# Four batch rows instead of two in the loop body of a fused attention kernel

**Profile.** How to read it: one execution, slowest core, us unless ns; L and a number is a source line. 1 busy time by engine, 2 the same in 40 slices (tenths; PEclk the granted TensorE clock), 3 DMA queues, 4 the chain that set the end, 5 groups by cost and what they waited for, 6 DMA issues and landing times.

```text
span 1029.3 us, 27039 instructions
## 1 busy us (share of the span) xinstructions
PE 903.5 (88%) x7495; PEld 637.8 (62%) x7495; DVE 765.0 (74%) x3072; ACT 699.9 (68%) x1540; POOL 692.7 (67%) x839
## 2 busy tenths in 40 slices
PE   2768999989989898998989898998989899899985
PEld 2656666656656565666657566665656566566653
DVE  3448888868778686877868687886868778688762
ACT  3335787867857576875758677675868767577673
POOL 7003888876858587785868678585868858588850
PEclk8867999999989898998989899898989989899997
DMA  5636555555535454552545455354545535455400
GB/s 189 214 83 144 135 125 124 126 119 119 123 79 129 92 124 111 128 124 69 129 102 124 100 129 128 74 124 103 124 95 129 129 77 123 109 124 115 99 8 11
DMA packets 84776, 116.18 MB, mean 113 GB/s; under 512 B 30852, under 2 KB 34500, under 8 KB 83908
## 3 DMA queue, kind: packets, MB, share of 16 engines
q1 hardware_dynamic: 84680, 115.25, 47.6%
HBM read 9.09 MB, written 4.26 MB: 13 GB/s over the span
## 4 chain that ended last, share of the span: by engine, by line
PE 71%; issue 10%; DVE 8%; ACT 5%; SPq 2%; DMA 2%; DVEq 1%; ACTq 0%; POOL 0%; POOLq 0%
PE m_bank L901 18%; PE o_bank L936 15%; PE s_bank L919 14%; PE l_bank L949 6%; PE b_bank L1002 5%; DVE unused L724 3%; PE a_bank L981 3%; PE b_bank L1021 3%; ACT log_sum L576 2%; ACT probs L536 2%; PE a_bank L970 2%; PE a_bank L971 2%; DVE nm_parts L738 2%; SPq L404 1%; PE b_bank L1012 1%
## 5 line engine op out<-in xcount | busy, mean ns | idle before, releaser
L724 DVE CUSTOM_DVE_ANT_0 unused<-m_bank,causal 128x512 bf16<-128x512 f32 (+3 forms) x1024 | 457.2, 484 | 127.6 <-PE m_bank L901 105.7
L536 ACT ACTIVATE probs<-s_bank 128x512 f32<-128x512 f32 x640 | 370.4, 597 | 101.6 <-PE s_bank L919 98.4
L462 POOL TENSOR_SCALAR_AFFINE_SELECT probs<-probs 128x640 f32<-128x640 f32 (+2 forms) x384 | 173.0, 482 | 281.2 <-ACT probs L536 280.9
L901 PE MATMUL m_bank<-stack 98*128 98x512 f32 (+3 forms) x1024 | 313.8, 369 | 26.7 <-DVE row_max L724 18.1
L919 PE MATMUL s_bank<-stack 100*128 100x512 f32 (+3 forms) x1024 | 279.1, 335 | 20.4 <-ACT probs L536 20.3
L901 PEld LDWEIGHTS m_bank<-stack 98*128 98x128 f32 x1024 | 181.8, 198 | 172.8 <-DVE row_max L724 76.8
L343 POOL TENSOR_TENSOR tail<-probs 128x768 f32<-128x768 f32 x124 | 227.1, 1832 | 10.3
L919 PEld LDWEIGHTS s_bank<-stack 100*128 100x128 f32 x1024 | 189.6, 197 | 45.4 <-issue 18.2
L936 PE MATMUL o_bank<-probs,values 128*32 128x512 f32 (+3 forms) x2048 | 197.7, 460 | 2.1 <-DVE mixed L767 2.1
L346 POOL TENSOR_TENSOR tail<-tail,probs 128x512 f32<-128x512 f32 x124 | 159.0, 1282 | 9.7
L349 POOL TENSOR_TENSOR tail<-tail,probs 128x256 f32<-128x256 f32 x124 | 90.7, 731 | 9.7
(11 more groups left out here) (104 smaller groups left out, 1146.6 us busy)
## 6 DMA issues: line engine op xcount, KB each, us to landing
stack<-nat SPq DMA_DIRECT2D x768, 128.0 KB, 2.3
stack<-codes_scratch SPq DMA_DIRECT2D x3, 2048.0 KB, 9.7
out_dram<-out_sb SPq DMA_DIRECT2D x32, 128.0 KB, 2.2
probs<-codes_scratch SPq DMA_DIRECT2D x4, 256.0 KB, 6.7
probs<-codes_scratch SPq DMA_DIRECT2D x1, 1024.0 KB, 11.8
stack<-nm_rows SPq DMA_DIRECT2D x64, 16.0 KB
probs<-in_L_attn_Wq_dram SPq DMA_DIRECT2D x2, 64.0 KB, 4.4
probs<-in_L_attn_Wk_dram SPq DMA_DIRECT2D x2, 64.0 KB, 3.7
```

The costliest lines, as they stand in the source:

```text
L462: ins = pool.affine_select(out=part, in_=part, compare_op=ALU.is_ge, fill=0.0, base=0, pattern=[[0, width], [1, P]], channel_multiplier=-1)
L536: act.activation(probs[:, g, half, k, :], s_bank[idx % 2][:], ACT.Exp).then_inc(exp_done, 1)
L724: ins = dve.tensor_tensor_reduce(out=unused[:, r % 2, col:col + extent * P], in0=src[:, col:col + extent * P], in1=causal[:, SEQ - extent ...
L901: ins = pe.matmul(dst[:, col:col + extent * P], st[0:ALIBI_ROWS, 0, head, diag:diag + P], st[0:ALIBI_ROWS, 1, head, 0:extent * P], start=T ...
```

**Old kernel.**

| what | before |
|---|---|
| median of 3 runs | 1032.51 us (1030.1 to 1033.47) |
| span of the profiled execution | 1029.3 us |
| instructions in it | 27,039 |
| TensorE matmuls busy | 903.5 us (88%), x7495 |
| VectorE busy | 765.0 us (74%), x3072 |
| ScalarE busy | 699.9 us (68%), x1540 |
| GpSimd busy | 692.7 us (67%), x839 |
| chain that ended last, by share | PE 71%, issue 10%, DVE 8%, ACT 5%, SPq 2%, DMA 2% |
| mean granted clock of TensorE | 0.932 |

**Task.**

```python
h = tanh(concat(emb1[x // 128], emb2[x % 128]) @ W.T + b)        # 32 x 512 x 64

def attn(x):                                                     # x = layernorm(h)
    q, k, v = heads(x @ Wq), heads(x @ Wk), heads(x @ Wv)         # 8 heads of 32
    wei = q @ k.T / sqrt(32) + slope[h] * (s - t)
    wei = softmax(where(s <= t, wei, -inf))
    return merge(wei @ v) @ Wo + bo

h = h + attn(layernorm(h))
out = h + layernorm(h) @ weight.T + bias
```

**Modification.** The body of the loop in `over_rows` holds four batch rows instead of two. The loop then makes six passes, for rows 4 to 27, and rows 28 and 29 join the straight code behind it. All five engines run through `over_rows`. The parity that chooses the buffers is that of the row, as before, and what a row does, its order and its waits on register values stay.

```diff
         def over_rows(eng, iteration):
 
-
             for b in range(4):
                 iteration(Row(b, b % 2, False))
-            with eng.Fori(2, BATCH // 2 - 1) as pair:
-                iteration(Row(2 * pair, 0, True))
-                iteration(Row(2 * pair + 1, 1, True))
-            for b in range(BATCH - 2, BATCH + 2):
+            with eng.Fori(1, BATCH // 4 - 1) as four:
+                for i in range(4):
+                    iteration(Row(4 * four + i, i % 2, True))
+            for b in range(BATCH - 4, BATCH + 2):
                 iteration(Row(b, b % 2, False))
```

**Estimate beforehand.** TensorE was taken to bound the kernel inside a pass, with 6.94 us extra per boundary; seven boundaries fewer gave 1032.5 - 48.6 = 984. The forecast was 985 us, between 977 and 1002.

**Outcome.** Faster: a run takes 4.3% less time than it did.

With four rows in the body the kernel takes 987.59 us (median of 4 runs, 984.02 to 991.47) against 1032.1 us before (median of 4 runs). The ratio is 0.9572, with a 95% interval of 0.9545 to 0.9599: 41 to 47 us less, 44.5 us by the medians.

The account below looks back on a forecast made before the run.

Parts of the forecast that it names:

- Seven boundaries fewer, and the sum: Loop over rows: seven of thirteen passes go, 7 x 6.94 = 48.6 us off the path, 1032.5 - 48.6 = 984.
- 14 late transposes: Wait table before the change: 14 late transposes for 39.0 us, taken as agreeing with the count of boundaries.
- The price of a boundary: Row holding a boundary takes 33.41 us against 26.47 us without; the extra 6.94 us are one boundary's price.
- How a boundary costs its time: At a boundary VectorE stands 2.61 and 2.16 us, TensorE 1.86 and 2.50 us; turns add up, later matmuls slow to 0.80 us.
- A price that does not hang on the length of the body: At each loop boundary: the 6.94 us do not depend on how many rows a pass holds.
- up to twice the price: Allowance for the remaining boundaries: with a longer body each may cost up to twice as much.
- Rows without a boundary at 26.47 us: Rows that lose their boundary should run like the 26.47 us row, loop row and straight code doing the same work.
- the allowance for slightly slower straight rows: Rows turned into straight code may run slightly slower than loop rows; no separate size given.
- The way to a slower kernel, a stall in every row of a longer body: Fetching a four-row body stalls every row: 24 x 6.94 us instead of 13 x 6.94 us, about 1109 us; slower 0.04.

**Why the prediction was right, and where its reasons were off.**

**Seven boundaries fewer, and the sum: right.** The prediction took the extra time of a batch row with a loop boundary (the place where a pass ends and the engines jump back), 6.94 us, seven times from 1032.5 us; this comes to 984 us, it forecast 985 us, and 987.59 us was measured. It counted thirteen passes, of which only twelve end in a jump back; from there to five jumps is seven as well. The 14 late transposes that it took as agreement are twelve at jumps and two others, which stay (1.2 us in all) when VectorE makes no jump. The main cause is the number of times that VectorE jumps back: with four rows in the body of VectorE alone, and two on all other engines, the kernel took 984.76 us, and with two rows for VectorE alone and four on the others 1035.68 us. With VectorE as straight code and all others as before it took 951.25 us.

**The price of a boundary: slightly too high.** 6.94 us came from one long row of 33.41 us, that of the first jump. Between the stores of output rows 2 and 28 the profiled execution before took 768.4 us and the one after 723.2 us. Less 26 x 26.5 us for the rows themselves, this leaves 6.6 us for each of twelve boundaries and 6.8 us for each of five: 45.2 us saved, where the prediction had 48.6. The kernel after was also 2.6 us later at the store of row 2, ahead of its first jump. The difference, 42.6 us, is nearly all of the 43.1 us between the two spans.

**How a boundary costs its time: wrong in part.** The prediction had the turns of several engines add up, each at its own point of the row, and counted a stop of TensorE of 1.86 us among them. Only VectorE's turn counted. The 1.86 us stood on the weight load of the transpose, which began at 224.49 us, 0.11 us after VectorE's operation that makes its input had ended. The chain of waits at that jump shows VectorE's two stops, 2.36 and 1.91 us, and nothing of another engine between them. The part of the cost that is not a stop is the clock: in the row with the first boundary TensorE is busy 28.84 instead of 25.68 us at a granted clock of 0.90 instead of 1.00, that is 3.16 of the 6.94 us; the other 3.78 us are idle time. Over all boundaries it is less: between the stores of rows 2 and 28 TensorE is busy 699.5 us before and 666.7 us with VectorE alone as straight code, or 2.7 us for each of twelve. At the second jump TensorE is busy for 0.78 of 3.00 us, and the granted clock then falls from 1.00 to 0.50, the lower of its two levels (1.2 of 2.4 GHz):

```profile
282.00:285.00 3.00, 0.78 (x6) 0.46 (x4) 0.93 (x2) 1.46 (x3) 2.68 (x5) 1.00 0.90 203
285.20:291.90 6.70, 4.78 (x18) 3.08 (x19) 4.26 (x14) 0.87 (x3) 2.66 (x3) 0.50 0.02 5
```

The Trainium skill, page "Runtime: NRT & Kernel Launch", section "Instruction fetch mechanics", says that a taken branch to code outside what the engine holds waits until that code has been brought in. The trace fits a stop that needs a long body: with four one-hot operations in the body of a loop of the embedding, VectorE jumps at 30.0 us, and its next operation stands idle for only 0.80 us, and that for TensorE:

```profile
29.92 0.49 DVE L708 TENSOR_SCALAR probs<-stack,code_id 128x1024 bf16 x1 [0.79 <-PE m_bank L882]
31.20 0.49 DVE L708 TENSOR_SCALAR probs<-stack,code_id 128x1024 bf16 x1 [0.80 <-PE m_bank L882]
```

The packets of code fit it as well. With four rows in the body of VectorE alone, three packets of 8 KB come with each of its jumps, one of them within the first stop and one within the second, and none come where only the other engines jump. That VectorE waits for just these packets is likely but not shown, as the trace names no release for the stops. Why there are two stops per jump stays open.

**A price that does not hang on the length of the body: right for VectorE, wrong for the other engines.** With eight rows the stops are 2.7 and 2.6 us, as with four (2.8 and 2.8), and a boundary cost 6.8 us with four rows against 6.6 us with two. The prediction allowed for up to twice the price. Five boundaries at that price would have been 5 x 6.94 = 35 us more, beyond its upper bound of 1002 us, so the range did not hold what the text allowed; it was not needed. But with four rows TensorE stops by itself, 9.3 us in five jumps, which it did not with two. As long as VectorE stops at the same moment this is mostly hidden. It is the likely reason why the kernel with two rows for VectorE alone and four for the others takes 1.0041 of the time before (1.0027 to 1.0055).

**Rows without a boundary at 26.47 us: right.** The two rows behind the boundary in the kernel after run like that; the first stretch holds what follows a boundary:

```profile
287.10:313.72 26.62, 25.95 (x207) 18.30 (x205) 21.32 (x92) 20.77 (x47) 17.66 (x22) 0.95 0.48 111
313.72:340.20 26.48, 25.59 (x214) 18.11 (x210) 22.61 (x95) 21.00 (x47) 21.50 (x25) 1.00 0.55 125
```

The two rows that became straight code took 26.62 and 26.90 us, between the stores of rows 25, 26 and 27, so the allowance for slightly slower straight rows was worth half a microsecond here. With everything straight the kernel took 956.69 us, and with VectorE alone straight 951.25 us.

**The way to a slower kernel, a stall in every row of a longer body: did not happen.** VectorE's stops came five times in six passes, once for each jump back.

**What to carry to other kernels.**

Read what a loop boundary costs from the difference between a row with one and a row without, average over several, and multiply by the jumps back; then ask through which engine the chain runs there, since a stop on another engine may be hidden behind it. Where each engine has its own loop, lengthen the body of that engine first and leave the others short: here VectorE alone as straight code gave 951.25 us, and all engines as straight code 956.69 us. When a stop ahead of TensorE goes, count the clock as well: 2.7 of the 6.6 us of a boundary were, on average, TensorE's longer busy time. And look for stops in the records of operations too: VectorE's second stop stood for the most part in a small operation that is listed with 1.66 us there and with 0.18 us elsewhere.

**What the runs showed of the hardware.**

A jump back over a long body stopped VectorE twice, each time for 2 to 3 us, whether the body held two, four or eight rows; where the other engines held two rows, a part of the second stop was in most cases recorded as the length of a small operation.

VectorE's code came in packets of 8 KB: with four rows for VectorE alone, one queue moved three at each of its five jumps and none at six jumps of the other engines alone. In the whole kernel that queue moved 79 packets before, 59 with VectorE alone at four rows, and 42 with VectorE alone as straight code.

The other queue of code moved 17 packets of 16 KB before, 18 with VectorE alone at four rows, 70 both with all engines and with all but VectorE at four rows, 64 with eight rows, and 58 with everything straight. TensorE stops by itself at its jumps with four rows (9.3 and 9.2 us in five jumps) and with eight (3.5 us in two), and not with two. So it is likely TensorE's code, held between passes with two rows in the body and brought in anew with four; the trace doesn't name the engine.

The granted clock at the end of the kernel changed with code that does the same work. With rows 28 and 29 straight and the loop otherwise as before it was 0.86 in a stretch that ran at 1.00 before, and the stretch took 24.17 instead of 21.86 us. This took back 2.3 of the 6.95 us that this kernel was ahead by, and what set it off isn't known.
